# A gated cross-attention and mixture-of-experts block: whole-chunk transfers, the context in five pieces, and a reordered start

## The edit

- A chunk of x (256 KB) comes in one transfer, not four; so does a chunk of the output go. Chunk 0's x is issued by ScalarE alone. The last chunk's output goes in two transfers, one a half, not eight.
- The context's 32 matrices come in pieces of 8, 8, 8, 4 and 4 instead of four of 8. TensorE transposes them four at a time; chunk 0's normalized x is transposed before the last two groups, and the last group's copy is split between ScalarE and VectorE.
- Chunk 0's router runs in two halves, the first ahead of the first expert matmuls. Chunk 1's statistics are split in two, the first half ahead of the second half's low part.
- The addition of epsilon to chunk 0's second variance moves from GpSimd to VectorE. GpSimd's third and fourth weight splits come after chunk 0's gates.
- ScalarE's high part of chunk 0's shared result, and VectorE's low part of it and first split of the second weights, come later. The unneeded transposes that fill TensorE's waits go from 30 to 24 at the start and from 11 to 3 ahead of the gates.

```diff
-    CTX_LOADS = 4
-    ROWS = NMAT * P // CTX_LOADS // P
+    CTX_PIECES = [8, 8, 8, 4, 4]
+    CTX_GROUPS = [(n, j) for n, size in enumerate(CTX_PIECES) for j in range(0, size, TILES)]
+    CTX_COPIES_ACT, CTX_COPIES_DVE = 5, 4
...
+        def ctx_bank(m, k):
+            return z[0] if m == CTX_BANKS - 1 and k >= 2 else z[m % Z_BANKS]
+        def ctx_tiles(m, k, tiles):
+            n, j = CTX_GROUPS[m]
+            size, a = CTX_PIECES[n], sum(CTX_PIECES[:n])
+            dst = ctxT[:, a:a + size, :].rearrange("d m o -> d (m o)").rearrange("d (p j) -> d p j", j=size)
+            src = ctx_bank(m, k)[:, :].rearrange("d (j p) -> d p j", j=TILES)
+            return dst[:, :, j + k:j + k + tiles], src[:, :, k:k + tiles]
...
-        def load_x(eng, c, qs=range(Q)):
-            for q in qs:
-                rows = x.rearrange("b (c q i) d -> c q b (i d)", q=Q, i=TILES)[c, q, :, :]
-                eng.dma_start(tiles_of(c)[32 * q:32 * q + 32, :], rows).then_inc(x_loaded[c], 16)
+        def load_x(eng, c):
+            rows = x.rearrange("b (c q i) d -> c q b (i d)", q=Q, i=TILES)[c, :, :, :]
+            eng.dma_start(tiles_of(c), rows).then_inc(x_loaded[c], 16)
+        def store_tiles(eng, c, i, n):
+            rows = out.rearrange("b (c q i) d -> c q b i d", q=Q, i=TILES)[c, :, :, i:i + n, :]
+            eng.dma_start(rows, out_sb[c % 2][:, i:i + n, :]).then_inc(out_stored[c % 2], 16)
...
-            load_x(sp, 0, (0, 1))
-            for n in range(CTX_LOADS):
+            for n, size in enumerate(CTX_PIECES):
...
-            for q in range(Q):
-                rows = out[:, LAST * POS + TILES * q:LAST * POS + TILES * q + 2, :]
-                sp.dma_start(rows, out_sb[LAST % 2][32 * q:32 * q + 32, 0:2, :]).then_inc(out_stored[LAST % 2], 16)
+            store_tiles(sp, LAST, 0, 2)
...
             def rsqrt_first(half):
                 own = slice(2 * half, 2 * half + 2)
-                pool.wait_ge(first_mean_var, half + 1)
-                pool.tensor_scalar(var_eps2[:, own], mean_var2[:, own, 1], EPS, None, ALU.add).then_inc(first_var_eps, 1)
...
             rsqrt1(1)
-            for n in range(2, 4):
-                lo_w1(n)
             pool.wait_ge(gates_done, 1)
-            for n in range(4, len(W1_LO_POOL)):
+            for n in range(2, len(W1_LO_POOL)):
                 lo_w1(n)
...
             def first_two():
+                router(0, range(0, 2))
...
-                router(0)
+                router(0, range(2, 4))
...
-            keep_awake(30, y_bank)
-            for m in range(CTX_BANKS):
+            keep_awake(24, y_bank)
+            for m in range(CTX_BANKS - 2):
                 transpose_ctx(m)
             transpose_xn(0)
             x_first()
+            for m in range(CTX_BANKS - 2, CTX_BANKS):
+                transpose_ctx(m)
...
-            keep_awake(11, y_bank)
+            keep_awake(3, y_bank)
             transpose_gates(0)
...
-            load_x(act, 0, (2, 3))
+            load_x(act, 0)
...
             copy_ctx(0)
+            copy_ctx(2)
+            copy_ctx(4)
             act.wait_ge(scales_loaded, 32)
             nc.scalar.activation(scales[:, :], scales_in[:, :], ACT.Tanh).then_inc(scales_ready, 1)
-            copy_ctx(2)
-            copy_ctx(4)
+            copy_xnT(0)
             copy_ctx(6)
-            copy_xnT(0)
+            copy_ctx(7, 0, 2)
...
             shared_t(0)
-            hi_t(0, 0)
             norm1(1, 0)
             norm1(1, 1)
             copy_gates(0)
             act.wait_ge(ctx_transposed, CTX_BANKS)
             copy_spread(0)
             copy_xnT(1)
+            hi_t(0, 0)
             copy_spread(2)
             copy_spread(3)
...
-            for q in range(Q):
-                rows = out[:, LAST * POS + TILES * q + 2:LAST * POS + TILES * q + 4, :]
-                act.dma_start(rows, out_sb[LAST % 2][32 * q:32 * q + 32, 2:4, :]).then_inc(out_stored[LAST % 2], 16)
+            store_tiles(act, LAST, 2, 2)
...
             def stats_first(half):
...
+                own = slice(2 * half, 2 * half + 2)
+                dve.wait_ge(first_mean_var, half + 1)
+                nc.vector.tensor_scalar(var_eps2[:, own], mean_var2[:, own, 1], EPS, None, ALU.add)\
+                  .then_inc(first_var_eps, 1)
...
-            copy_ctx(7)
+            copy_ctx(7, 2, 2)
...
             lo_first(0)
+            stats1(1, range(0, 2))
             lo_first(1)
-            stats1(1)
+            stats1(1, range(2, 4))
             means1(1)
             shift_logits(0)
...
             gates(0)
-            low(0, 0)
             copy_gates_first()
-            lo_w2(0)
             dve.wait_ge(ctx_transposed, CTX_BANKS)
             copy_spread(1)
...
+                    if c == 0 and u == 1:
+                        lo_w2(0)
+                    if c == 0 and u == 2:
+                        low(0, 0)
```

More of the change, by code:

```diff
@@ L166, in gated_moe_block @@
         early = gates_all[:, :, :].rearrange("p e c -> p (e c)")
-        ctx_raw = early[:, 0:NMAT * P].rearrange("p (n j d) -> p n j d", n=CTX_LOADS, j=ROWS)
+        ctx_raw = early[:, 0:NMAT * P].rearrange("p (m d) -> p m d", m=NMAT)
         w1_raw = x_sb[:, NTILE - NE:NTILE, :]
@@ L184, in gated_moe_block @@
         w1_loaded, w2_loaded = [sem(f"w1_loaded{n}") for n in range(2)], [sem(f"w2_loaded{n}") for n in range(2)]
-        ctx_loaded = [sem(f"ctx_loaded{n}") for n in range(CTX_LOADS)]
+        ctx_loaded = [sem(f"ctx_loaded{n}") for n in range(len(CTX_PIECES))]
         x_loaded = [sem(f"x_loaded{n}") for n in range(NCHUNK)]
@@ L265, in gather @@
                 if c == 1:
-                    sp.wait_ge(ctx_copied_act, CTX_BANKS // 2)
-                    sp.wait_ge(ctx_copied_dve, CTX_BANKS // 2)
+                    sp.wait_ge(ctx_copied_act, CTX_COPIES_ACT)
+                    sp.wait_ge(ctx_copied_dve, CTX_COPIES_DVE)
                 for n in own:
@@ L291, in store @@
                 sp.wait_ge(out_ready, c + 1)
-                for q in range(Q):
[L293 to L296, removed]
-            load_x(sp, 0, (0, 1))
-            for n in range(CTX_LOADS):
-                rows = ctx_w.rearrange("m o d -> (m o) d")[n * ROWS * P:(n + 1) * ROWS * P, :]
-                sp.dma_start(ctx_raw[:, n, :, :].rearrange("p j d -> p (j d)"),
-                             rows.rearrange("(p j) d -> p (j d)", j=ROWS)).then_inc(ctx_loaded[n], 16)
+                store_tiles(sp, c, 0, TILES)
+            for n, size in enumerate(CTX_PIECES):
+                m = sum(CTX_PIECES[:n])
+                rows = ctx_w.rearrange("m o d -> (m o) d")[m * P:(m + size) * P, :]
+                sp.dma_start(ctx_raw[:, m:m + size, :].rearrange("p j d -> p (j d)"),
+                             rows.rearrange("(p j) d -> p (j d)", j=size)).then_inc(ctx_loaded[n], 16)
             load_x(sp, 1)
@@ L346, in _ @@
             sp.wait_ge(out_ready, LAST + 1)
-            for q in range(Q):
-                rows = out[:, LAST * POS + TILES * q:LAST * POS + TILES * q + 2, :]
-                sp.dma_start(rows, out_sb[LAST % 2][32 * q:32 * q + 32, 0:2, :]).then_inc(out_stored[LAST % 2], 16)
-            sp.wait_ge(out_stored[0], 16 * Q * (NCHUNK // 2))
-            sp.wait_ge(out_stored[1], 16 * Q * (NCHUNK // 2 + 1))
+            store_tiles(sp, LAST, 0, 2)
+            sp.wait_ge(out_stored[0], 16 * (NCHUNK // 2))
+            sp.wait_ge(out_stored[1], 16 * (NCHUNK // 2 + 1))
         @block.gpsimd
@@ L454, in transpose_ctx @@
             def transpose_ctx(m):
-                n, j = m * TILES // ROWS, m * TILES % ROWS
+                n, j = CTX_GROUPS[m]
                 pe.wait_ge(ctx_loaded[n], 16)
@@ L460, in transpose_ctx @@
                 for i in range(TILES):
-                    mm = nc.tensor.transpose(z[m % Z_BANKS][:, i * P:(i + 1) * P], ctx_raw[:, n, j + i, :],
+                    if m == CTX_BANKS - 1 and i == 2:
+                        pe.wait_ge(ctx_copied_act, 3)
+                    mm = nc.tensor.transpose(ctx_bank(m, i)[:, i * P:(i + 1) * P], ctx_raw[:, sum(CTX_PIECES[:n]) + j + i, :],
                                              ident[:, :])
@@ L479, in x_first @@
             def x_first():
-                pe.wait_ge(x_loaded[0], 16 * Q)
+                pe.wait_ge(x_loaded[0], 16)
                 for half in range(2):
@@ L535, in transpose_xn2, with router @@
                 mm.then_inc(xn2_transposed, 1)
-            def router(c):
+            def router(c, tiles=range(TILES)):
                 p = c % 2
                 if c == 0:
-                    pe.wait_ge(first_lo, 2)
+                    pe.wait_ge(first_lo, tiles[-1] // 2 + 1)
                     pe.wait_ge(first_added, 2)
@@ L550, in router @@
                     pe.wait_ge(out_ready, c - 2)
-                for i in range(TILES):
+                for i in tiles:
                     sl = slice(i * P, (i + 1) * P)
@@ L556, in router @@
```

(45 more changed lines are left out.)

## What the kernel has to compute

```python
# x: (32, 128, 128); itok: (128,); ctx: (32, 128, 128)
w = ctx[itok]                                              # one matrix a position
x = x + tanh(g_xattn) * einsum('bsd,sod->bso', layernorm(x), w)
xt = layernorm(x).reshape(n, 128)                          # n = 4096 tokens
shared = relu(xt @ sW1 + sb1) @ sW2 + sb2
probs = softmax(xt @ router_W + router_b)                  # 15 experts
top_p, top_i = top_k(probs, 3)
cw = zeros((n, 15)).at[arange(n)[:, None], top_i].set(top_p)
h = relu(einsum('nd,edh->neh', xt, eW1) + eb1)
ye = einsum('neh,ehd->ned', h, eW2) + eb2
x = x + tanh(g_ffn) * (shared + einsum('ned,ne->nd', ye, cw))
```

## Where the time went without the edit

| | before |
|---|---|
| median of 3 runs | 249.95 us (248.81 to 250.41) |
| the profiled execution's own time | 248.19 us |
| its span in the trace | 246.4 us |
| TensorE matmuls, busy | 234.1 us (95%) |
| VectorE, busy | 186.7 us (76%) |
| ScalarE, busy | 138.2 us (56%) |
| GpSimd, busy | 163.2 us (66%) |

### Profiler output for the unedited kernel

One profiled execution on the slowest core, in us unless ns is written; L12 is line 12 of the kernel. 1 busy time (PEld: TensorE's weight loads), 2 busy tenths in 40 slices (PEclk: granted clock), 3 DMA queues, 4 the chain that ended last, 5 costly groups with the idle time before them and its releaser, 6 DMA issues.

```text
span 246.4 us, 4840 instructions
## 1 busy us (share of the span) xinstructions
PE 234.1 (95%) x1362; PEld 188.2 (76%) x1362; DVE 186.7 (76%) x526; ACT 138.2 (56%) x265; POOL 163.2 (66%) x181
## 2 busy tenths in 40 slices
PE   7689899889999999999999999999999999999992
PEld 7557688568878887788778887888878878877881
DVE  3588997967799588977898689966897698745551
ACT  2276756646845883468427762579346645554431
POOL 2226786848995866496848966597459764897740
PEclk9999999999999999999999999999999999999997
DMA  5893398438873599479416962395018801880101
GB/s 192 289 309 104 99 351 273 127 97 294 301 244 99 179 373 307 113 241 405 130 49 172 405 217 58 92 375 223 3 48 281 354 7 49 274 364 3 43 1 43
DMA packets 30540, 46.73 MB, mean 190 GB/s; under 512 B 4377, under 2 KB 23098, under 8 KB 28466
## 3 DMA queue, kind: packets, MB, share of 16 engines
q1 hardware_dynamic: 29936, 46.17, 55.8%
q10 hardware_dynamic: 578, 0.26, 0.5%
HBM read 36.73 MB, written 2.34 MB: 159 GB/s over the span
## 4 chain that ended last, share of the span: by engine, by line
PE 86%; DVE 6%; DMA 4%; issue 1%; SPq 1%; ACT 1%; POOL 0%; DVEq 0%; ACTq 0%
PE z L595 12%; PE y_bank L625 12%; PE y_bank L626 12%; PE y_bank L624 12%; PE z L597 11%; PE z L596 11%; DMA gates_all<-in_ctx 4%; PE att_bank L514 2%; PE att_bank L571 2%; PE att_bank L676 1%; PE flip_bank L534 1%; PE small_bank L656 1%; PE flip_bank L476 1%; PE small_bank L555 1%; PE small_bank L553 1%
## 5 line engine op out<-in xcount | busy, mean ns | idle before, releaser
L424 POOL TENSOR_TENSOR t_lo<-t_all,t_hi 128x512 fp32r<-128x512 f32 x98 | 128.1, 1319 | 48.6 <-ACT t_hi L872 47.9
L872 ACT ACTIVATE t_hi<-t_all 128x512 fp32r<-128x512 f32 x128 | 78.8, 626 | 73.7 <-DVE t_all L1151 72.4
L1151 DVE SCALAR_TENSOR_TENSOR t_all<-z,neg_b1T,gates_all 128x512 f32<-128x512 f32 x120 | 87.7, 743 | 24.6 <-PE z L597 17.1
L595 PE MATMUL z<-x_hi,w_hi 128*128 128x512 f32 x126 | 53.1, 421 | 0.0
L625 PE MATMUL y_bank<-t_hi,w_lo 128*128 128x512 f32 x128 | 50.6, 395 | 0.0
L626 PE MATMUL y_bank<-t_lo,w_hi 128*128 128x512 f32 x128 | 50.5, 394 | 0.0
L624 PE MATMUL y_bank<-t_hi,w_hi 128*128 128x512 f32 x128 | 50.4, 394 | 0.0
L597 PE MATMUL z<-x_hi,w_lo 128*128 128x512 f32 x126 | 49.8, 395 | 0.0
L596 PE MATMUL z<-x_lo,w_hi 128*128 128x512 f32 x126 | 49.5, 393 | 0.0
L1160 DVE TENSOR_TENSOR t_lo<-t_all,t_hi 128x512 fp32r<-128x512 f32 x30 | 25.2, 842 | 9.2 <-ACT t_hi L872 6.5
L625 PEld LDWEIGHTS y_bank<-t_hi,w_lo 128*128 128x128 f32 x128 | 24.1, 188 | 5.8
(11 more groups left out here) (155 smaller groups left out, 271.4 us busy)
## 6 DMA issues: line engine op xcount, KB each, us to landing
gates_all<-gates_scratch SPq DMA_DIRECT2D x16, 1024.0 KB, 7.2
ctx_of_pos<-ctxT SPq DMA_DIRECT2D x112, 64.0 KB, 2.4
gates_all<-gates_scratch SPq DMA_DIRECT2D x14, 512.0 KB, 5.1
gates_all<-gates_scratch SPq DMA_DIRECT2D x8, 768.0 KB, 8.9
gates_all<-in_ctx SPq DMA_DIRECT2D x4, 512.0 KB, 7.0
x_sb<-in_x SPq DMA_DIRECT2D x30, 64.0 KB, 2.0
out_dram<-out_sb SPq DMA_DIRECT2D x28, 64.0 KB, 1.7
x_sb<-in_L_ffn_eW SPq DMA_DIRECT2D x1, 512.0 KB, 5.0
```

Source lines behind the costliest of these rows:

```text
L424: pool.tensor_tensor(t_lo[n][:, :], t[n], t_hi[n][:, :].bitcast(F32), ALU.subtract).then_inc(t_lo_made_pool, 1)
L595: nc.tensor.matmul(zu, w1_hi[:, u, :], x2_hi[p][:, :], start=True, stop=False)
L872: nc.scalar.activation(t_hi[n][:, :], t[n], ACT.Copy).then_inc(t_hi_made, 1)
L1151: nc.vector.scalar_tensor_tensor(t[n], z[u % Z_BANKS][:, :], neg_b1T[:, u:u + 1], gates_all[:, u - 1, :], ALU.max, ALU.mult).then_inc(t_re ...
```

## Expected

TensorE, working from about 31 us to its last matmul with one 2 us wait, was taken as the bound; 2.75 - 0.4 + 1.2 = 3.5 us saved, taken as 3.3, gave 246.7 us, range 245.3 to 248.2.

## Measured

The kernel now needs 4.4% more time.

The changed kernel takes 260.24 us in the median of 4 runs (260.02 to 262.49), against 250.07 us in 4 runs before (248.81 to 250.41). The ratio is 1.044, with a 95% interval of 1.037 to 1.051: slower by about 10 us, where 3.3 us less was forecast. The profiled execution took 260.34 us, with a span of 258.5 us.

A forecast was written before the change was run, and what follows sets the result against it.

The forecast's parts named there:

- The change can only act before 31 us and after the last matmul: TensorE works without a gap from about 31 us, apart from one 2 us wait, and the change leaves those matmuls alone.
- the context's last piece: At the front: it lands at 11.8 us, with one issue fewer ahead (0.46 us) and then four transposes, not eight.
- The context's pieces bring 1.2 us: At the front: fewer issues and transposes and a copy shared by two engines save 1.2 us, as transfers limit the arrival.
- The logits start 0.4 us earlier: At the front: VectorE does half of chunk 1's statistics (0.86 us in all) ahead of the last split, saving 0.4 us.
- the variance's addition on VectorE saves 0.3: At the front: adding to the variance on VectorE saves perhaps 0.3 us.
- With GpSimd waiting, the gate products save 0.85 us: Before 31 us: the gate product and the product before it both run fast while GpSimd waits, saving 0.85 us.
- Some 0.4 us are given back at the second layer: First second-layer matmuls: splits moved behind the gates make them wait some 0.4 us longer relative to the gates.
- One issue at the end saves 1.2 us: After the last matmul: ScalarE's four issues (1.78 us) become one of 0.45; the larger transfer may land 0.15 us later.
- The strongest way to the other side: Fewer warm-up transposes halve the clock between 22 and 34 us, giving about 254 us; slower by over 1% had chance 0.04.

## Looking back

### Why the prediction was wrong

The prediction was 246.7 us, 245.3 to 248.2; measured were 260.2 us. **The main cause of the slowdown is the form and place of the transfers of x and of the output. With them in quarters again, as before, and everything else changed, the kernel takes 251.5 us, 8.7 us less.** The pattern of the single transfer has the 4 quarters outermost and runs on 4 of the 16 DMA engines, and chunk 0's x is issued beside the context's first pieces, no longer ahead of them. It lands at 11.9 us, not at 5.0. VectorE waits 8.9 us for it, TensorE then waits 3.4 us for VectorE's copies of the context, and from 12 to 24 us TensorE's granted clock is at half. With the pattern's 32 batches outermost, so that 16 engines work (a kernel for measuring only, its tokens meet other matrices), x lands at 8.4 us and the kernel takes 253.0 us; with the four-engine transfer issued ahead of the context x lands at 7.6 us and it takes 255.8 us. The other cause is the place of three splits of VectorE and ScalarE: with them put back besides, the kernel in quarters goes from 251.5 to 249.9 us, the time before the change.

Point by point:

- **The change can only act before 31 us and after the last matmul.** This held for most of it: of the span's 12.1 us, 8.3 are lost by the transposes of chunk 1's gates and 1.4 behind VectorE's last operation. The 2.4 us between them contain a second stretch at half clock, near 59 us, that costs 1.5 us; the other 0.9 us come in small parts up to about 140 us, and no run here explains them.
- **The step that failed: x in one transfer was given no price at all, and the context's last piece was taken as what the start waits for.** The sum counted the issues that stand ahead of the context. It did not ask when x arrives, on how many engines it moves, or who stands behind it: VectorE's statistics of x come in program order ahead of its copies of the context. In one run of the kernel before with only chunk 0's x in one such transfer, VectorE waits 10.4 us, TensorE 5.4 us behind it, and the kernel takes 254.4 us against 249.1.
- **The context's pieces bring 1.2 us.** They brought nothing. With the transfers in quarters, where x arrives 0.3 to 1.0 us later than before, chunk 0's cross product starts at 15.3 us, and before the change it started at 14.7. The last transposes of the context now come behind the transposes of x, which wait for VectorE's normalization: the last two groups start at 12.7 us without any wait for data. So it is the new order and no longer the arrival that sets their start, and TensorE stands idle for 1.5 us before the cross product, where it was 0.5.
- **The logits start 0.4 us earlier, and the variance's addition on VectorE saves 0.3.** The first is right: from the first high part of chunk 0's normalized x to the logits it was 3.07 us, and is 2.52. The second is not: from the cross product to that high part it was 4.25 us, and is 4.53 us with the transfers in quarters and the splits back, in a trace whose clock is whole there. VectorE's two additions of 0.17 us stand ahead of its own normalization: before, that began as soon as GpSimd's result was there, and now it begins 0.5 us behind it.
- **With GpSimd waiting, the gate products save 0.85 us.** Right. From the logits to the transposes of chunk 0's gates it was 4.16 us, and is 3.26; the gate product took 0.65 us and takes 0.22.
- **Some 0.4 us are given back at the second layer, by the splits that move behind the gates.** The mechanism is right and the size is off by more than four times: from the gates' transposes to the first second-layer matmul it was 5.37 us and is 7.13, 1.8 us more. The prediction gave no working for its 0.4. The split of the shared result that took 0.69 us takes 1.66 us in its new place, beside GpSimd's splits, and the matmul waits for it.
- **One issue at the end saves 1.2 us.** ScalarE's issue was not 0.45 but 1.09 us, and the data took longer on 4 engines: from VectorE's last operation to the end it was 3.5 us and is 4.8. With 16 engines the issue took 0.63 us and the end 2.7 us, so that even there the gain was 0.8 us.
- **The strongest way to the other side: the shorter warm-up halves the clock, 254 us.** The clock did fall, to 0.50 from 12 to 24 us, but behind TensorE's wait for x's sake, not for want of warm-up. With both warm-ups put back the kernel takes 259.8 us (one run), and the clock reads 0.50 from 14 to 18 us again. With the transfers in quarters, the splits back and the short warm-up, the mean granted clock of ten runs is 0.981 to 1.000, against 0.987 to 1.000 in thirteen runs of the kernel before.

What stays open: how the delay of x beside the context comes about inside an engine, whether by turns between the two queues or by waiting its turn. Whether one whole transfer on 16 engines, issued ahead of the context, would be as early as the quarters was not run. And which of the small parts that are left cancel which: with the transfers in quarters and the splits back, the kernel is 0.6 us behind the one before at the cross product and 0.6 us ahead at the gates, and the parts were not run apart.

### What to carry to other kernels

When transfers are joined into one, look at the outermost dimension of both patterns before counting the issues that are saved: here a 4 in that place turned 16 DMA engines into 4, and 32 in that place was worth 7 us, though in a kernel whose rows then lay in another order than the work needs. Quarters of 32 rows kept both the order and the engines. For each first load, ask when it lands and which queued work of an in-order engine stands behind the wait, not only how long the last load takes. And price an operation that is moved by the rows of its new neighbourhood: a split of 0.7 us took 1.7 us just behind one of GpSimd's.

### What the runs showed of the hardware

- Transfers whose pattern has 4 outermost move at 89 to 112 GB/s with a quarter of the DMA engines busy, and leave 4 small packets each; with 32 outermost they leave 16 and reach 398 GB/s. The later chunks of x show it too: four such loads, 1 MB, are issued at 50 us in the changed kernel, and from 54 to 60 us the busy share is 0.26 at 102 GB/s.
- Four busy engines seem to hold up transfers that use all sixteen: with x issued first on four of them, the context's first transposes started at 8.61 us; with half of x ahead in quarters, at 5.6 to 6.7 us in three traces.
- A large issue isn't always short: ScalarE's one store of 128 KB with 4 outermost took 1.09 and 1.15 us to issue in two traces, where four of 32 KB took 1.78 us together. With 32 outermost it took 0.63 us, and SyncE's store of the same size, issued just ahead, took 0.54 to 0.55 us either way.
- VectorE's split of the shared result (128x512) took 0.69 us where it began ahead of one of GpSimd's, and 1.66 us where it began behind one; its first split of the second weights took 0.96 and 1.24 us, both times with one of GpSimd's under way. The gate product of 60 columns took 0.65 us beside GpSimd and 0.22 us with GpSimd idle.
